# A gated-attention and expert block on one core: the first projection, the rank of four front steps, and the closing normalization are rearranged

## What was changed

Front: TensorE runs projections(0) ahead of transposes(1) and of the modulation products. GpSimd takes the reciprocal deviations of a step ahead of the inverse norms that stood before them, and decayed_keys(0) ahead of the key squares of steps 6 and 7. ScalarE evacuates the last step ahead of keep_decays.

End: VectorE subtracts from the second expert weights and biases their mean over the output channels, before the expert blocks, so that every expert row has mean zero. The rows of a token are joined as first + ratio * second, where the ratio is that of the two expert weights; the sum's common factor goes into the epsilon of the variance (eps_of). ScalarE takes the squares with a sum along the row, VectorE scales by the reciprocal deviation and gamma in one instruction, and adds to x. SyncE and ScalarE each issue half of the row loads, in four groups of 1, 1, 2 and 4 steps, and half of the last step's stores. The buffers and semaphore names, which change with this, are left out.

```diff
...
@@ -271,6 +271,27 @@
 
         X_GROUPS = ((0, 1), (1, 2), (2, 4), (4, NT))
         FIRST, REST = 5, 7
+
+        y_v = y_rows.rearrange("(b m i k) d -> b i m (k d)", b=B, i=C, k=2)
+        out_v = out.rearrange("b (n c i) d -> n b i c d", c=NC, i=C)
+        Y_GROUPS = ((0, 1), (1, 2), (2, 4), (4, NT))
+
+        def load_pairs(eng, half):
+
+            for m in range(4):
+                eng.wait_ge(S(f"y_stored{m}"), 16 * (NB // 4))
+            for g, (lo, hi) in enumerate(Y_GROUPS):
+                wait(eng, S(f"rows_in{g}"), 16 * (NB // 4))
+                for b in range(2 * half, 2 * half + 2):
+                    eng.dma_start(qk_flat[b * C:(b + 1) * C, lo * 2 * W:hi * 2 * W].rearrange("p (m w) -> p m w", w=2 * P),
+                                  y_v[b, :, lo * NC:hi * NC]).then_inc(S(f"rows_in{g}"), 16)
+
+        def store_out(eng, half, first, last):
+
+            for n in range(first, last):
+                eng.wait_ge(S("x3_ready"), n + 1)
+                for b in range(2 * half, 2 * half + 2):
+                    eng.dma_start(out_v[n, b], rows_of(xs[:, n], b)).then_inc(S("out_stored"), 16)
 
         @block.sync
         def _(sp):
@@ -337,19 +358,11 @@
                     load_rows(j * 4 + m, m)
 
 
-            for m in range(4):
-                sp.wait_ge(S(f"y_stored{m}"), 16 * (NB // 4))
-            y_v = y_rows.rearrange("(b n c i k) d -> n b i c (k d)", b=B, c=NC, i=C, k=2)
-            for n in range(NT):
-                m = n % 4
-                wait(sp, S(f"rows_in{m}"), 16 * (NB // 4 + B * (n // 4)))
-                for b in range(B):
-                    sp.dma_start(rows_of(qk_flat[:, n * 2 * W:(n + 1) * 2 * W], b), y_v[n, b]).then_inc(S(f"rows_in{m}"), 16)
-            out_v = out.rearrange("b (n c i) d -> n b i c d", c=NC, i=C)
-            for n in range(NT):
-                sp.wait_ge(S("x3_ready"), n + 1)
-                for b in range(B):
-                    sp.dma_start(out_v[n, b], rows_of(xs[:, n], b)).then_inc(S("out_stored"), 16)
+            load_pairs(sp, 0)
+            for n in range(NT - 1):
+                store_out(sp, 0, n, n + 1)
+                store_out(sp, 1, n, n + 1)
+            store_out(sp, 0, NT - 1, NT)
             sp.wait_ge(S("out_stored"), 16 * B * NT)
 
 
@@ -493,11 +506,11 @@
             for n in range(4, NT - 1):
                 a_step(n)
             spread_values(0)
+            a_step(NT - 1)
             keep_decays(0, ps[6:8])
+            decay_gates(1)
             act.wait_ge(S("slots_zeroed"), 2)
             spread_decay(0)
-            a_step(NT - 1)
-            decay_gates(1)
 
 
             gates(0)
@@ -531,6 +544,7 @@
             nc.scalar.activation(lgx, lgx, ACT.Exp).then_inc(S("exp_ready"), 1)
             act.wait_ge(S("eb_ready"), 1)
             act.wait_ge(S("w1_in"), 16 * 3)
+            act.wait_ge(S("centred"), 1)
 
             def expert(i):
                 return act.value_load(ebi[0:1, i:i + 1].bitcast(I32) if isinstance(i, int) else ebi[0:1, bass.ds(i, 1)].bitcast(I32), min_val=0, max_val=E - 1)
@@ -559,34 +573,27 @@
             gelu(NB - 1, 1)
 
 
-            def share(n, j, m):
-                act.wait_ge(S(f"rows_in{m}"), 16 * (NB // 4 + B) + 16 * B * j)
-                wait(act, S("x3_ready"), n - 3)
-                for b in range(B):
-                    last = nc.scalar.activation(ysum[m][:, b * P:(b + 1) * P], cols(qk_flat, (n * B + b) * 2 * P, P), ACT.Copy, scale=cols(tw1, n * B + b, 1))
-                last.then_inc(S("share_ready"), 1)
-
-            def deviation(n, m):
+            def squares(n):
+
+                act.wait_ge(S("pair_ready"), n + 1)
+                wait(act, S("square_ready"), n - 1)
+                for b in range(B):
+                    u = n * B + b
+                    last = nc.scalar.activation(ps[4 * (n % 2) + b][:, 0:P], ysum[n % 4][:, b * P:(b + 1) * P], ACT.Square, accum_out=squares_of[:, u:u + 1])
+                last.then_inc(S("square_ready"), 1)
+
+            def deviation(n):
+
                 act.wait_ge(S("varC"), n + 1)
-                ws4 = lnb[2 + m]
-                nc.scalar.activation(ws4[:, 5 * B:6 * B], ws4[:, 4 * B:5 * B], ACT.Sqrt).then_inc(S("stdC"), 1)
-
-            def scale_sums(n, m):
-
-                act.wait_ge(S("factors_ready"), n + 1)
-                ws4 = lnb[2 + m]
-                for b in range(B):
-                    last = nc.scalar.activation(ysum[m][:, b * P:(b + 1) * P], ysum[m][:, b * P:(b + 1) * P], ACT.Identity,
-                                                scale=ws4[:, 6 * B + b:6 * B + b + 1], bias=ws4[:, 3 * B + b:3 * B + b + 1])
-                last.then_inc(S("scaledC"), 1)
-
+                wait(act, S("rstdC"), n - 3)
+                nc.scalar.activation(stdC[n % 4], squares_of[:, n * B:(n + 1) * B], ACT.Sqrt).then_inc(S("stdC"), 1)
+
+            load_pairs(act, 1)
             for n in range(NT):
-                share(n, n // 4, n % 4)
-                if n >= 1: deviation(n - 1, (n - 1) % 4)
-                if n >= 2: scale_sums(n - 2, (n - 2) % 4)
-            deviation(NT - 1, 3)
-            scale_sums(NT - 2, 2)
-            scale_sums(NT - 1, 3)
+                squares(n)
+                if n >= 1: deviation(n - 1)
+            deviation(NT - 1)
+            store_out(act, 1, NT - 1, NT)
 
 
         @block.tensor
@@ -635,6 +642,7 @@
             pe.wait_ge(S("modt_evac"), 1)
             pe.wait_ge(S("w_first"), 16 * FIRST)
             transposes(0)
+            projections(0)
             transposes(1)
             pe.wait_ge(S("w_rest"), 16 * REST)
             pe.wait_ge(S("cbc_ready"), 1)
@@ -644,7 +652,6 @@
             for i, j in enumerate((3, 4)):
                 last = nc.tensor.matmul(ps[7][:, 3 * P + 4 * i:3 * P + 4 * i + 4], wmods[:, j * D:(j + 1) * D], csil[:, :], start=True, stop=True)
             last.then_inc(S("mod_done"), 1)
-            projections(0)
             for n in range(2, NT):
                 transposes(n)
                 projections(n - 1)
@@ -835,6 +842,8 @@
 
             def result(i, m, e):
                 pe.wait_ge(S("gelu_ready"), i + 1)
+                if isinstance(i, int):
+                    pe.wait_ge(S("centred"), 2)
                 wait(pe, S("y_ready"), i - 1)
                 for c in range(FC):
                     last = nc.tensor.matmul(ps[4 + m][:, 0:P], ge[m][:, c * P:(c + 1) * P], w2s[:, bass.ds(e * F + c * P, P)], start=(c == 0), stop=(c == FC - 1))
@@ -1252,8 +1261,18 @@
                 then(V.tensor_reduce(zs, lgx3[:, :, 0:E], AX, ALU.add))
                 then(V.tensor_scalar(zs, zs, EPS_GATE, 1.0, ALU.mult, ALU.add))
                 then(V.tensor_tensor(tws, zs, lgx3[:, :, E], ALU.add))
-                then(V.reciprocal(tw1, tws))
-                then(V.tensor_tensor(tw2, tw1, lgx3[:, :, E], ALU.mult))
+                then(V.scalar_tensor_tensor(out=eps_of, in0=tws, scalar=EPS_LN, in1=tws, op0=ALU.mult, op1=ALU.mult))
+
+            def centre(t, sums, k):
+
+                V.tensor_reduce(sums, t, AX, ALU.add).then_inc(S("row_sums"), 1)
+                dve.wait_ge(S("row_sums"), k + 1)
+                V.scalar_tensor_tensor(out=t, in0=sums.unsqueeze(2).to_broadcast(list(t.shape)), scalar=-1.0 / D, in1=t, op0=ALU.mult, op1=ALU.add).then_inc(S("centred"), 1)
+
+            dve.wait_ge(S("w1_in"), 16 * 3)
+            centre(wtab.rearrange("p (e w) -> p e w", e=E)[:, :, F + FC:EW], b2_sums, 0)
+            dve.wait_ge(S("w2_in"), 16)
+            centre(w2s.rearrange("p (r d) -> p r d", d=D), w2_sums, 1)
 
             def write_index(i, j, m4):
                 wait(dve, S(f"y_stored{m4}"), 16 * j)
@@ -1299,46 +1318,45 @@
                 bias2(i, i % 4)
 
 
-            def sum_rows(n, m):
-                dve.wait_ge(S("share_ready"), n + 1)
-                for b in range(B):
-                    last = V.scalar_tensor_tensor(out=ysum[m][:, b * P:(b + 1) * P], in0=cols(qk_flat, (n * B + b) * 2 * P + P, P), scalar=cols(tw2, n * B + b, 1),
-                                                  in1=ysum[m][:, b * P:(b + 1) * P], op0=ALU.mult, op1=ALU.add)
-                last.then_inc(S("sum_ready"), 1)
-                dve.wait_ge(S("sum_ready"), n + 1)
-                wait(dve, S("scaledC"), n - 3)
-                statistics(n, 2 + m, "C", ysum[m], "factors_ready", 3)
-                dve.wait_ge(S("aggrC"), n + 1)
-                wait(dve, S("rstdC"), n - 3)
-                k = 2 + m
-                V.tensor_scalar(lnb[k][:, 4 * B:5 * B], lnb[k][:, 0:2 * B].rearrange("p (b s) -> p b s", s=2)[:, :, 1], EPS_LN, None,
-                                ALU.add).then_inc(S("varC"), 1)
-
-            def norm_factors(n, m):
+            def combine(n):
+
+                g = 0 if n < 1 else 1 if n < 2 else 2 if n < 4 else 3
+                dve.wait_ge(S(f"rows_in{g}"), 16 * (NB // 4 + B))
+                wait(dve, S("x3_ready"), n - 3)
+                y = ysum[n % 4]
+                for b in range(B):
```

(59 more changed lines are left out.)

## The program it belongs to

```python
mod = (_silu(L0_c) @ L0_wmod).reshape(L0_c.shape[0], 6, 1, -1)
sa, ca, ga, sb, cb, gb = (mod[:, 0], mod[:, 1], mod[:, 2], mod[:, 3], mod[:, 4], mod[:, 5])
h = _layernorm(x, axis=-1) * (1 + ca) + sa
x = x + ga * _L0_attn_ref(h, ...)
h = _layernorm(x, axis=-1) * (1 + cb) + sb
x = x + gb * _L0_ffn_ref(h, ...)

def _L0_ffn_ref(x, Wg, bg, W1, b1, W2, b2, gamma, beta):
    w = jax.nn.softmax(xf @ Wg + bg, axis=-1)
    top_w, top_idx = jax.lax.top_k(w, K)
    top_w = top_w / (top_w.sum(axis=-1, keepdims=True) + EPS_GATE)
    cw = jnp.zeros((T, num_experts), xf.dtype).at[jnp.arange(T)[:, None], top_idx].add(top_w)
    for e in range(num_experts):
        h = jax.nn.gelu(xf @ W1[e] + b1[e], approximate=False)
        y = h @ W2[e] + b2[e]
        out = out + cw[:, e:e + 1] * y
    mu = out.mean(axis=-1, keepdims=True)
    var = out.var(axis=-1, keepdims=True)
    out = (out - mu) / jnp.sqrt(var + EPS_LN) * gamma + beta
```

## Baseline

| what | before |
| --- | --- |
| median of 3 runs (range) | 496.48 us (493.97 to 498.33) |
| the profiled execution's own time | 501.12 us |
| its span in the trace | 499.3 us |
| busy: PE / DVE / ACT / POOL | 64% / 72% / 49% / 44% of the span |
| loads of y_rows at the end | 32 issues of 128.0 KB, median 4.6 us to landing |
| stores of the result | 32 issues of 64.0 KB, median 1.8 us to landing |

### Its profile

How to read it: one execution, slowest core, us unless ns; L and a number is a source line. 1 busy time by engine, 2 the same in 40 slices (tenths; PEclk the granted TensorE clock), 3 DMA queues, 4 the chain that set the end, 5 groups by cost and what they waited for, 6 DMA issues and landing times.

```text
span 499.3 us, 16102 instructions
## 1 busy us (share of the span) xinstructions
PE 320.7 (64%) x5453; PEld 258.6 (52%) x5454; DVE 358.2 (72%) x1208; ACT 244.3 (49%) x463; POOL 218.0 (44%) x202
## 2 busy tenths in 40 slices
PE   1897876556565666747530788878888989991000
PEld 1564543444444354535420678878888888881000
DVE  5578759798979798798963366666666666651996
ACT  1174475446445354633222346555555655551873
POOL 1048720208574655747567044654554443442000
PEclk9999898565566655655555699999999999997555
DMA  7801700304041931560012121211211212214943
GB/s 207 149 0 21 161 6 8 87 3 109 24 125 52 256 81 51 147 197 31 26 38 85 29 59 49 56 48 52 58 49 56 58 48 58 56 47 103 224 95 84
DMA packets 41218, 38.61 MB, mean 77 GB/s; under 512 B 9533, under 2 KB 35648, under 8 KB 40144
## 3 DMA queue, kind: packets, MB, share of 16 engines
q1 hardware_dynamic: 33648, 27.51, 23.7%
q0 software_dynamic: 4352, 8.47, 5.3%
q10 hardware_dynamic: 3168, 1.94, 1.4%
HBM read 25.75 MB, written 12.67 MB: 77 GB/s over the span
## 4 chain that ended last, share of the span: by engine, by line
DMA 21%; DVE 20%; PE 19%; issue 14%; SPq 3%; ACT 1%; POOL 1%; DVEq 1%; ACTq 0%; POOLq 0%
DMA work<-sorted_rows 12%; PE ps L833 8%; DMA work<-a_rows 7%; PE ps L703 3%; PE ps4x L715 2%; DVE work L1013 2%; DVE work L1038 2%; PE ps L825 2%; DVE work L1263 2%; SPq L302 2%; DVE work L998 2%; DVE work L1305 2%; DVE xs L1061 2%; DVE work L1261 1%; POOL sorted_rows L1394 1%
## 5 line engine op out<-in xcount | busy, mean ns | idle before, releaser
L1449 POOL DMA_INDIRECT y_rows<-work x72 | 70.9, 984 | 99.6 <-DVE work L1278 94.4
L1394 POOL DMA_INDIRECT sorted_rows<-h2x,pos x64 | 70.2, 1097 | 27.5 <-issue 17.1
L833 PE MATMUL ps<-work,gz 128*128 128x128 f32 x576 | 80.8, 285 | 0.2 <-issue 0.2
L840 PE MATMUL ps4x<-kv,work 128*128 x576 | 78.2, 279 | 0.9 <-ACT work L547 0.9
L1273 DVE TENSOR_TENSOR work<-ps,gz 128x512 f32<-128x512 f32 x72 | 49.6, 690 | 39.2 <-PE ps L833 39.2
L547 ACT ACTIVATE work<-work 128x512 f32<-128x512 f32 x72 | 45.4, 630 | 65.2 <-DVE work L1273 41.9
L833 PEld LDWEIGHTS ps<-work,gz 128*128 128x128 f32 x576 | 71.7, 196 | 2.3 <-issue 0.3
L840 PEld LDWEIGHTS ps4x<-kv,work 128*128 128x128 f32 x576 | 70.9, 194 | 1.3 <-issue 1.3
L542 ACT ACTIVATE gz<-qk 128x644 f32 x72 | 53.2, 740 | 12.5 <-issue 8.2
L998 DVE TENSOR_TENSOR_SCAN work<-work,diag 128x512 f32<-128x512 f32 x32 | 39.3, 1236 | 10.6 <-DMA work<-a_rows 10.5
L825 PE MATMUL ps<-ct,work 128*128 128x128 f32 x72 | 22.1, 307 | 36.1 <-DMA work<-sorted_rows 36.1
(11 more groups left out here) (201 smaller groups left out, 680.2 us busy)
## 6 DMA issues: line engine op xcount, KB each, us to landing
work<-a_rows SPq DMA_DIRECT2D x32, 256.0 KB, 5.4
work<-sorted_rows SPq DMA_DIRECT2D x72, 65.0 KB, 1.8
qk<-y_rows SPq DMA_DIRECT2D x32, 128.0 KB, 4.6
qk<-in_w SPq DMA_DIRECT2D x1, 2048.0 KB, 11.7
out_x<-xs SPq DMA_DIRECT2D x32, 64.0 KB, 1.8
y_rows<-work POOLq DMA_INDIRECT x72, 2.3
xs<-in_x SPq DMA_DIRECT2D x4, 256.0 KB, 8.3
sorted_rows<-h2x,pos POOLq DMA_INDIRECT x64, 2.7
```

The source lines that it names most:

```text
L833: last = nc.tensor.matmul(ps[2 + m][:, c * P:(c + 1) * P], w1e[m4][:, c * P:(c + 1) * P], xTe[m], start=True, stop=True)
L840: last = nc.tensor.matmul(ps[4 + m][:, 0:P], ge[m][:, c * P:(c + 1) * P], w2s[:, bass.ds(e * F + c * P, P)], start=(c == 0), stop=(c == FC ...
L1394: nc.gpsimd.indirect_dma_start(sorted_rows, bass.IndirectOffsetOnAxis(ap=pos[q % 2][:, k * B + b:k * B + b + 1], axis=0), h2x[q % 2][:, b, ...
L1449: nc.gpsimd.indirect_dma_start(y_rows, bass.IndirectOffsetOnAxis(ap=idy[m].bitcast(I32), axis=0), ye[m], None, bounds_check=bound, oob_is_ ...
```

## Expected

The prediction took VectorE as dense up to the scan loop and the row loads as bounding the first half of the end. Front -3, hand-over +1.2 and end -2.5 summed to -4.3, so 492.2 us, range 487.5 to 497.5.

## Timing with the edit

Faster: a run takes 2.9% less time than it did.

The kernel takes 483.31 us (median of 4 runs, 481.72 to 486.42) against 497.4 us before on the same chip: a ratio of 0.9706, 95% interval 0.9659 to 0.9752, or 14.1 us less. The forecast was 492.2 us, 4.3 us less.

What follows compares the result with a forecast made beforehand.

Steps and rivals of the forecast that it cites:

- a change within 1%: Whole kernel: chance 0.46, beside 0.42 for faster by over 1% and 0.12 for slower by over 1%.
- The end: Closing steps: shorter VectorE steps behind loads that bound the first half, plus stores on two queues: minus 2.5 us.
- the bytes are the same: Row loads at the end: 4.2 MB at 221 GB/s fill the DMA engines up to about 475 us.
- The smaller step: VectorE's step at the end falls from 4.18 us to about 3.3, eight times 0.9.
- The split of the last stores: End of the kernel: stores on two queues give 0.7 us more.
- The sign that was misread: Row loads at the end: DMA engines taken as full up to about 475 us at 221 GB/s.
- The front: Start to the scan loop, where VectorE is dense: about 3 us gained and carried through to the end.
- The first projection ahead of the modulation products: Front: TensorE starts step 0 about 1 us earlier, no longer behind products awaiting the last weight at 15.67 us.
- Reciprocal deviations ahead of the powers: Front: VectorE's 1.64 us stall for a reciprocal deviation behind a power on GpSimd goes (1.6).
- The first decayed keys and ScalarE's last evacuation moved ahead: Front: of VectorE's 4.11 us wait for the last key squares perhaps 1 comes back, decayed keys preceding two squares.
- The centring: Hand-over: four VectorE passes, at most 13.8 us, nearer 11, against 10.50 us of idle time: plus 1.2 us.
- The way to a slower kernel: End: about 501 us if issuing half the loads holds ScalarE until they land, first squares near 475 us.

Runs made afterwards that it cites:

- the tail's two orders alone put back: Changed kernel with first decayed keys again behind key squares of steps 6 and 7, ScalarE's last evacuation again behind keep_decays: 484.49 us, ratio 0.9695 to the kernel before.
- The front alone: Kernel before with only the front's four moves (ScalarE's order, TensorE's order, both GpSimd orders): 490.27 us, ratio 0.9785.
- the end alone: Changed kernel with all four front orders put back, keeping centred weights, joined rows, ScalarE squares and grouped loads on two queues: 492.49 us, ratio 0.9803 to the kernel before.

## Review

### Why the forecast was too small

It was right that the kernel gets faster and where, though it gave a change within 1% slightly more weight (0.46) than this outcome (0.42). It was wrong in size by a factor of three: 4.3 us forecast, 14.1 measured (ratio 0.9706, interval 0.9659 to 0.9752), outside the range. Two terms were mis-sized, each by five to six microseconds; the gain has two main causes, a front that is some 9 us shorter and row loads that run at 315 instead of 221 GB/s. The forecast's own figures also don't add up exactly (the end comes to 2.7 to 2.9 us and not 2.5, the front to 3.6, of which 3 were carried), but that explains little of the miss.

**The end: -2.5 forecast, -7.8 in the trace. This is where a step failed.** The forecast held that the row loads bound the first half of the closing steps because "the bytes are the same": 4.2 MB at 221 GB/s, with the DMA engines full. That took the rate of these loads on one queue for the limit of the DMA engines. With half of the loads issued by ScalarE they ran at 315 GB/s in one window, the last group was there by 464.89 us, and VectorE did not wait for it. With all loads put back on SyncE's queue alone, and nothing else changed, the rate was 197 to 210 GB/s, VectorE waited 3.97 us for the last group, and from the last scatter to the end of the last addition it took 41.37 us: 42.18 before, 35.54 with the change. So all but 0.8 of these 6.6 us hang on issuing half of the loads from ScalarE. With 32 small loads instead of 16 in groups, on the two queues, the rate was 316 GB/s, so the larger transfers are not the cause. The forecast's mechanism, that with the old rate the shorter VectorE step brings little, was right; with the old rate it brings 0.8 us. The smaller step (3.11 us, against 4.18 before and 3.3 forecast) pays only because the rows come in time. The split of the last stores gave 1.2 us more, where 0.7 were forecast: from the last addition to the end it took 4.03 us in both kernels without it and 2.80 to 2.91 in the six with it.

The sign that was misread is the DMA share. It stood at 1.15 and looked like engines that can take no more; with two queues it was 1.11 at 315 GB/s. The trace before could have warned: from 211 to 217 us, while the expert weights landed over all 128 partitions, the engines moved 366 GB/s at a share of 1.07, and SyncE's queue alone 1.79 MB of it (298 GB/s). The Trainium skill, "Perfetto Trace Analysis", section "Identifying the Most-Contended Engine", says that for DMA one should go by HBM utilization, since occupancy over 16 engines misleads; the traces agree, as a share of 1.15 stood beside 204 GB/s (one queue put back) and 1.11 beside 315.

**The front: -3 forecast, about -9 measured.** With the front's moves alone the kernel took 490.27 us against 500.98, and the second step's state updates began at 83.31 us instead of 91.76. The parts, by the marks of the traces:

- The first projection ahead of the modulation products: 1 us forecast, 3.2 measured when it alone was put back (state updates at 85.94 us instead of 82.70). The forecast counted the wait for the last weight. What it left out is that TensorE runs at half rate early on, so that the modulation products, which take 2.08 us for their first eight matmuls ahead of the projection, take 1.06 behind it, while the projection's first two 128x512 matmuls take 2.08 us in either place. The 3.2 us are good to about a microsecond, as the starts of step 2 differ by up to 1.6 us between executions with the same order.
- Reciprocal deviations ahead of the powers: 1.6 forecast, the one wait that stood in a row. From the transposes of step 2 to those of step 7 it was 28.11 us before and 25.40 with the first projection alone put back, which leaves this order as the only difference in that stretch: 2.7 us. The powers of 2.9 us each stood in front of more than one step: besides the 1.64 us, VectorE waited 0.61 us for the last reciprocal deviation, and TensorE behind these two waits 2.41 and 1.81 us.
- TensorE's clock, not forecast at all: 1.7 us. Before, TensorE's granted clock fell while it projected step 6, behind its waits for those deviations, and the projection's two 128x512 key matmuls took 1.92 us instead of 1.02. First the two rows, before and changed, then the windows of the kernel before, then of the changed one:

```profile
56.51 1.92 PE L618 MATMUL ps<-work,wks 128*128 128x512 f32 x2
```

```profile
50.03 1.02 PE L625 MATMUL ps<-work,wks 128*128 128x512 f32 x2
```

```profile
50.00:55.00 5.00, 3.19 (x18) 2.07 (x20) 4.19 (x12) 2.32 (x4) 5.00 (x3) 1.00 1.00 226
55.00:60.00 5.00, 5.00 (x18) 2.77 (x15) 3.30 (x7) 1.66 (x4) 2.94 (x3) 0.66 0.81 169
```

```profile
45.00:50.00 5.00, 3.94 (x23) 2.40 (x22) 4.81 (x15) 2.19 (x5) 5.00 (x2) 1.00 1.06 236
50.00:55.00 5.00, 5.00 (x28) 3.31 (x27) 1.98 (x4) 3.98 (x7) 3.10 (x3) 1.00 0.72 148
```

  In 55 to 60 us the mean was 0.66, which mixes the two levels of 2.4 and 1.2 GHz, after TensorE had waited 1.81 us for step 7 and had been busy for 3.19 of the 5 us before. In the changed kernel it stayed at 1.00. It stayed there too with the front's moves alone, with the first projection alone put back, and with the tail's two orders alone put back; with the old front under the new end it was 0.66 again. No run changed the clock by itself, so that the waits made it fall is read from these traces. The stretch from the transposes of step 7 to the start of its projections was 6.88 us before and 5.19 in the changed kernel, without the fall.
- The first decayed keys and ScalarE's last evacuation moved ahead: 1 us forecast, 1.2 measured when these two orders alone were put back. It does not come from VectorE's wait of 4.11 us for the last key squares, on which the forecast counted. With the two orders put back that wait was 1.34 us, so most of it went because TensorE's last projection came earlier; and with the new order VectorE's waits for the last three key squares add up to 5.59 us, against 5.81 before. What went with the new order is the 1.55 us that VectorE waited for TensorE soon behind the last key sum, in the kernel before and with the two orders put back alike.

Together 3.2 + 2.7 + 1.7 + 1.2 = 8.8 of the 9.06 us between the traces.

**The centring: +1.2 forecast, +0.4 measured.** The four passes took 11.3 us (1.21, 1.23, 4.41 and 4.42), near the forecast's 11, in an idle time of 10.50 us; the first copy of the expert blocks came 0.91 us after the first transpose began instead of 0.48. From that transpose to the last scatter it took 175.12 us instead of 175.99, so even these 0.4 us do not show at the end of the blocks.

**The way to a slower kernel did not open.** The forecast saw 501 us if ScalarE were held by the issuing of its loads until they had landed. Issuing its half of the loads held ScalarE to about 452.9 us, and its first squares began at 453.60 us, as soon as the first rows were joined.

Open: why half of the loads on ScalarE's queue lifts the rate. The two queues also write different halves of the partitions at the same time, and SyncE's queue alone moved 298 GB/s where its transfers spanned all 128 (weights, with rows of another length), so the partitions written may count and not the number of queues; no run separated the two. The front alone and the end alone gained 10.7 and 8.5 us on their chip, together more than the whole's 14.1 us on another; on the same chip the changed kernel with smaller loads gained 17.7 us, which agrees within the intervals of 2.5 us. The attention steps' wait for decay rows differs by up to 4 us between the traces (9.2 to 13.1 us), and why was not tried.

### What to carry to other kernels

A transfer rate seen in one stretch is the rate of those transfers on that queue, and not the limit of the DMA engines, until another queue or another spread over partitions has been tried; a DMA share near 1 doesn't tell the two apart, so look at GB/s, and at the highest GB/s elsewhere in the same trace. A stall of a microsecond early in a chain can cost more than itself: find every step that the same order delays, and look whether TensorE's granted clock falls behind the gap. A wait is priced by what made its releaser late: a large wait may go by itself when an earlier engine is freed, or move to the row before it, so add up the waits of a stretch.

### What the runs showed of the hardware

- One queue with 1 KB rows into 32 partitions a transfer moved 197 to 233 GB/s in the windows that it filled, the lowest of them with every transfer already issued; two queues, one for each half of the partitions, moved 283 to 340 GB/s in theirs, with transfers of 128 KB as with larger ones. One queue with transfers over 128 partitions moved 298 GB/s (1.79 MB from 211 to 217 us of the trace before). The Trainium skill, "DMA: Bandwidth & Descriptors", section "Issuing engines are not separate DMA queues", says that starting DMAs on several engines saves only the time to initiate them, as all run on the same 16 engines. For these row loads the measurement differs and decides: 6.1 us between one queue and two on the same chip (489.38 us with 16 loads on one, 483.32 with 32 on two), with the one queue's issuing over some 13 us before its last rows landed.
- Before and after, the first step's 128x512 query projection takes 2.08 us on TensorE and those of later steps 1.13, while the granted clock of both stretches is given as 1.00: the durations show the slow start, the clock's column doesn't. Where the fast durations begin differs from one execution to the next: with the same order of the front the transposes of step 2 began between 21.86 and 23.48 us.
